# Keys of the neighbour search in two banks and half a pair ahead, and 24 instead of 16 half units of dense work beside the attention stage

**Trace summary.** The page is one execution under the profiler, slowest core; times in us unless marked ns, Lnnn a source line. Parts: engine busy times, 40 slices in busy tenths (PEclk is TensorE's granted clock), DMA queues, the critical chain, the costliest instruction groups (busy, mean ns, idle before and its releaser), DMA issues.

```text
span 1667.3 us, 14781 instructions
## 1 busy us (share of the span) xinstructions
PE 1007.8 (60%) x3848; PEld 574.9 (34%) x3848; DVE 1177.6 (71%) x1855; ACT 797.2 (48%) x1143; POOL 1061.4 (64%) x808
## 2 busy tenths in 40 slices
PE   1444545555555455444417888888888688888810
PEld 1433425344443454433413333333333222222200
DVE  4555568787789568799859999999999555555400
ACT  1223242423334222333326766666666588888700
POOL 7788788867676555700048787878780047777777
PEclk9755566555555655555557888878788789999955
DMA  3222323333333322232255666666575323333211
GB/s 77 59 69 61 73 56 83 86 77 73 81 76 73 72 60 61 63 68 56 51 114 123 158 149 163 157 161 153 142 173 141 98 66 81 81 81 80 67 18 18
DMA packets 141151, 150.07 MB, mean 90 GB/s; under 512 B 104595, under 2 KB 106727, under 8 KB 141070
## 3 DMA queue, kind: packets, MB, share of 16 engines
q1 hardware_dynamic: 102670, 123.36, 29.7%
q0 software_dynamic: 38400, 25.78, 8.7%
HBM read 90.93 MB, written 58.00 MB: 89 GB/s over the span
## 4 chain that ended last, share of the span: by engine, by line
PE 32%; DVE 30%; issue 17%; ACT 11%; POOL 7%; DMA 2%; SPq 1%; DVEq 0%; ACTq 0%
POOL out_dram L662 6%; PE psum_all L1676 4%; PE psum_all L1546 4%; PE psum_all L1706 4%; PE psum_all L1547 3%; ACT side L692 3%; DVE acc L1211 3%; PE psum_all L1741 3%; DVE match L1077 3%; ACT c1t L818 2%; PE psum_all L1695 2%; PE psum_all L1761 2%; DVE e_prod L1031 2%; DVE n_sum L1355 2%; DVE x1n L1352 2%
## 5 line engine op out<-in xcount | busy, mean ns | idle before, releaser
L651 POOL DMA_INDIRECT keep<-table,table_i x200 | 313.8, 1569 | 243.4 <-issue 243.4
L662 POOL DMA_INDIRECT out_dram<-keep,last_idx x200 | 240.4, 1202 | 163.5 <-DVE keep L1477 91.7
L637 POOL DMA_INDIRECT keep<-in_x_dram,src_i x200 | 246.6, 1233 | 134.7 <-DVE psum_all L1008 74.4
L640 POOL DMA_INDIRECT keep<-in_x_dram,dst_i x200 | 259.4, 1297 | 61.0 <-issue 61.0
L1546 PE MATMUL psum_all<-key_diff,side 100*125 100x126 f32 x400 | 126.3, 417 | 196.4 <-ACT side L692 190.9
L1077 DVE SCALAR_TENSOR_TENSOR match<-psum_all,src_key,count_row 125x125 f32<-125x125 f32 x200 | 55.3, 339 | 175.6 <-PE psum_all L1547 175.6
L1546 PEld LDWEIGHTS psum_all<-key_diff,side 100*125 100x125 f32 x400 | 100.7, 310 | 227.7 <-ACT side L692 195.1
L1676 PE MATMUL psum_all<-c1t,wc 96*64 96x500 f32 x336 | 139.2, 795 | 1.6 <-ACT c1t L818 1.6
L1706 PE MATMUL psum_all<-h1t,wc_bh 64*96 64x500 f32 x168 | 96.3, 654 | 49.1 <-ACT c1t L818 49.1
L818 ACT ACTIVATE c1t<-psum_all,bc 96x500 f32<-96x500 f32 x168 | 105.7, 667 | 40.8 <-PE psum_all L1706 39.0
L1522 PE MATMUL psum_all<-ident,wh 125*65 125x125 f32 x200 | 51.8, 411 | 118.5 <-DVE acc L1211 83.6
(11 more groups left out here) (199 smaller groups left out, 2523.3 us busy)
## 6 DMA issues: line engine op xcount, KB each, us to landing
xn<-in_x_dram SPq DMA_DIRECT2D x42, 480.0 KB
out_dram<-resn SPq DMA_DIRECT2D x42, 480.0 KB
src_b<-src_dram SPq DMA_DIRECT2D x25, 390.6 KB
decay<-decay_dram SPq DMA_DIRECT2D x25, 253.9 KB
last_dram<-last_t SPq DMA_DIRECT2D x50, 125.0 KB, 3.1
last_b<-last_dram SPq DMA_DIRECT2D x25, 250.0 KB, 5.9
same_b<-same_dram SPq DMA_DIRECT2D x25, 250.0 KB, 6.7
fill_dram<-fill SPq DMA_DIRECT2D x25, 250.0 KB, 4.4
```

What stands on the lines that cost most here:

```text
L637: pool.indirect_dma_start(out=keep[:, t, 0, :], out_offset=None, in_=x, in_offset=bass.IndirectOffsetOnAxis(ap=src_i[:, t:t + 1], axis=0)) ...
L640: pool.indirect_dma_start(out=keep[:, t, 1, :], out_offset=None, in_=x, in_offset=bass.IndirectOffsetOnAxis(ap=dst_i[:, t:t + 1], axis=0)) ...
L651: pool.indirect_dma_start(out=keep[:, t, 0, :], out_offset=None, in_=table, in_offset=bass.IndirectOffsetOnAxis(ap=table_i[:, t:t + 1], ax ...
L662: pool.indirect_dma_start(out=out, out_offset=bass.IndirectOffsetOnAxis(ap=last_idx[:, t:t + 1], axis=0), in_=keep[:, t, 0, :], in_offset= ...
```

**Starting point.**

| what | value |
|---|---|
| median of three runs | 1671.67 us |
| profiled execution, and its span | 1669.08 us, 1667.3 us |
| PE, DVE, ACT, POOL busy | 60%, 71%, 48%, 64% of the span |
| chain that ended last, by engine | PE 32%, DVE 30%, issue 17%, ACT 11%, POOL 7% |
| first sum over a pair's rows (L1008) in steps 3, 4 and 5 | 145.16, 182.60, 219.05 us |
| the same in steps 13 and 14 | 450.20, 481.71 us |
| the same in steps 17, 18 and 19 | 576.46, 613.70, 650.94 us |
| two `side` activations on ScalarE | 2.14 us |
| load of the first dense unit (xn) | 858.82 us |
| table gathers (L651), first and last start | 854.1, 1259.5 us |

**Reference program.**

```python
h = relu(layernorm(x))
# layer 0, attention: hw = h @ W
e = leaky_relu((hw @ att_src)[src] + (hw @ att_dst)[dst], 0.2)
alpha = softmax of e over the edges of one destination
x = x + tanh(segment_sum(alpha[:, None] * hw[src], dst) + bias)
# layer 1, messages
h = relu(layernorm(x))
m = gelu(gelu(concat(h[src], h[dst], edge_attr) @ W_m1 + b_m1) @ W_m2 + b_m2)
boxes = segment_sum(m, dst)
c = gelu(gelu(concat(h, boxes) @ W_c1 + b_c1) @ W_c2 + b_c2)
x = x + h + gelu(c @ W_c2 + b_c2)
```

**Modification.** The search's keys now go to bank 6 for the first half of a pair and to bank 3 for the second. TensorE writes the keys of a half while VectorE is at the half before (`keys_after`), and ScalarE makes the sides of pair q + 1 at the places where it made those of pair q; both have one call ahead of step 0. The half units of dense work give up bank 6: they share banks 4 and 5 in another order, and the turning of a unit waits for the result of the unit before. Their number goes from 16 to 24, so that steps 0 to 23 have one each, and the dense stage has 38 units instead of 42, in 19 trips instead of 21, with the same 25 fills.

```diff
--- before.py
+++ after.py
@@ -11,7 +11,7 @@
 SEARCH_AT = {0: (0, 1), 1: (2, 3), 2: (4, 5), 3: (6, 7), 4: (8, 9), 6: (10,), 7: (11,), 8: (12,), 9: (13,),
              11: (14,), 12: (15,), 13: (16,), 14: (17,), 16: (18, 19), 17: (20, 21), 18: (22, 23), 20: (24,)}
 STEPS = 28
-EARLY = 16
+EARLY = 24
 
 
 def gnn_two_layer_kernel(
@@ -746,15 +746,16 @@
                     act.wait_ge(az2_ps, d)
                 for q in range(2):
                     act.wait_ge(ac1_ps, 2 * d + q + 1)
-                    act.activation(c1at[:, q, :], psum[5 + q][0:HC, 0:UE], ACT.Gelu, bias=bc1[:, 0:1])\
+                    act.activation(c1at[:, q, :], psum[5 - q][0:HC, 0:UE], ACT.Gelu, bias=bc1[:, 0:1])\
                         .then_inc(ac1_ok, 1)
 
             def gelu_out_early(d):
                 act.wait_ge(az2_ps, d + 1)
                 if d >= 1:
                     act.wait_ge(aback_ps, d)
-                act.activation(g2at[:, :], psum[4][:, 0:UE], ACT.Gelu, bias=bc2[:, 0:1]).then_inc(ag2_ok, 1)
-
+                act.activation(g2at[:, :], psum[5][:, 0:UE], ACT.Gelu, bias=bc2[:, 0:1]).then_inc(ag2_ok, 1)
+
+            sides(0)
             for k in range(STEPS):
                 js, qs = ATTEND_AT.get(k, ()), SEARCH_AT.get(k, ())
                 if 1 <= k <= EARLY:
@@ -763,8 +764,8 @@
                     square_early(k)
                 if k < PAIRS:
                     square_edges(k)
-                if qs:
-                    sides(qs[0])
+                if qs and qs[0] + 1 < PAIRS:
+                    sides(qs[0] + 1)
                 if js and js[0] >= 1:
                     square_last(js[0] - 1)
                 if k < EARLY:
@@ -776,7 +777,8 @@
                 if k in chunk_at:
                     exps(chunk_at[k])
                 for q in qs[1:]:
-                    sides(q)
+                    if q + 1 < PAIRS:
+                        sides(q + 1)
                 if k < EARLY:
                     turned_early(k)
                     gelu_hidden_early(k)
@@ -1071,7 +1073,7 @@
                 dve.wait_ge(key_ps, half + 1)
                 if half >= 1:
                     dve.wait_ge(found_ok, half)
-                ps = psum[3][0:P, 0:TE * P1].rearrange("p (j d) -> p j d", d=P1)
+                ps = psum[6 - 3 * s][0:P, 0:TE * P1].rearrange("p (j d) -> p j d", d=P1)
                 for j in range(TE):
                     t = TP * q + TE * s + j
                     dve.scalar_tensor_tensor(out=match[:, j, :], in0=ps[:, j, 0:P], scalar=src_key[:, t:t + 1],
@@ -1141,7 +1143,7 @@
                     dve.wait_ge(avar_ok, d + 2)
                 elif d >= 1:
                     dve.wait_ge(d_ares, 32 * d)
-                dve.tensor_tensor(resa[:, :, :].rearrange("p j d -> p (j d)"), psum[5][0:P, :],
+                dve.tensor_tensor(resa[:, :, :].rearrange("p j d -> p (j d)"), psum[4][0:P, :],
                                   s1a[:, :, :].rearrange("p j d -> p (j d)"), ALU.add).then_inc(ares_ok, 1)
 
             mark = [0]
@@ -1535,14 +1537,14 @@
             def keys(q, s, chunks_before):
                 half = 2 * q + s
                 pe.wait_ge(side_ok, 2 * (q + 1))
-                if half >= 1:
-                    pe.wait_ge(match_ok, TE * half)
-                    pe.wait_ge(counts_ok, half)
-                if chunks_before:
+                if half >= 2:
+                    pe.wait_ge(match_ok, TE * (half - 1))
+                    pe.wait_ge(counts_ok, half - 1)
+                if s == 1 and chunks_before:
                     pe.wait_ge(weight_ok, chunks_before)
                 for i in range(TE):
                     e = slice((s * TE + i) * P, (s * TE + i + 1) * P)
-                    to = psum[3][0:P, i * P1:(i + 1) * P1]
+                    to = psum[6 - 3 * s][0:P, i * P1:(i + 1) * P1]
                     pe.matmul(to, side[0:RR, 0, e], key_diff[0:RR, 0, :], start=True, stop=False)
                     last = pe.matmul(to, side[0:RR + 1, 1, e], key_diff[0:RR + 1, 1, :], start=False, stop=True)
                 last.then_inc(key_ps, 1)
@@ -1588,6 +1590,7 @@
                 pe.wait_ge(ah1_ok, d + 1)
                 if d >= 1:
                     pe.wait_ge(ag2_ok, d)
+                    pe.wait_ge(ares_ok, d)
                 for i in range(TE):
                     last = pe.transpose(psum[4][:, i * P:(i + 1) * P],
                                         h1a[:, 2 * i:2 * i + 2, :].rearrange("p j d -> p (j d)"), ident[0:P, 0:P])
@@ -1595,26 +1598,30 @@
 
             def hidden_early(d):
                 pe.wait_ge(aturn_ok, d + 1)
-                if d >= 1:
-                    pe.wait_ge(ares_ok, d)
-                    pe.wait_ge(ac1_ok, 2 * d)
                 for q in range(2):
-                    pe.matmul(psum[5 + q][0:HC, 0:UE], wc1_bh[D:2 * D, :] if q else wc1_h[:, :],
+                    pe.matmul(psum[5 - q][0:HC, 0:UE], wc1_bh[D:2 * D, :] if q else wc1_h[:, :],
                               h1at[q * D:(q + 1) * D, :], start=True, stop=True).then_inc(ac1_ps, 1)
 
             def out_early(d):
                 pe.wait_ge(ac1_ok, 2 * d + 2)
                 for q in range(2):
-                    last = pe.matmul(psum[4][q * D:(q + 1) * D, 0:UE], wc2[:, :], c1at[:, q, :],
+                    last = pe.matmul(psum[5][q * D:(q + 1) * D, 0:UE], wc2[:, :], c1at[:, q, :],
                                      start=True, stop=True)
                 last.then_inc(az2_ps, 1)
 
             def back_early(d):
                 pe.wait_ge(ag2_ok, d + 1)
                 for i in range(TE):
-                    last = pe.transpose(psum[5][0:P, i * 2 * D:(i + 1) * 2 * D], g2at[:, i * P:(i + 1) * P], ident[:, :])
+                    last = pe.transpose(psum[4][0:P, i * 2 * D:(i + 1) * 2 * D], g2at[:, i * P:(i + 1) * P], ident[:, :])
                 last.then_inc(aback_ps, 1)
 
+            def keys_after(q, s, chunks_before):
+                if s == 0:
+                    keys(q, 1, chunks_before)
+                elif q + 1 < PAIRS:
+                    keys(q + 1, 0, chunks_before)
+
+            keys(0, 0, 0)
             for k in range(STEPS):
                 js, qs = ATTEND_AT.get(k, ()), SEARCH_AT.get(k, ())
                 c = chunk_at.get(k)
@@ -1622,7 +1629,7 @@
                 if c is not None:
                     logits_by_row(c, sum(len(SEARCH_AT[e]) for e in SEARCH_AT if e < k))
                 if qs:
-                    keys(qs[0], 0, chunks_before)
+                    keys_after(qs[0], 0, chunks_before)
                 if js:
                     turn_weighted(js[0], 0)
                 if c is not None:
@@ -1630,7 +1637,7 @@
                 if 1 <= k <= EARLY:
                     back_early(k - 1)
                 if qs[1:]:
-                    keys(qs[0], 1, chunks_before)
+                    keys_after(qs[0], 1, chunks_before)
                 if js:
                     turn_weighted(js[0], 1)
                 if c is not None:
@@ -1638,9 +1645,9 @@
                 if js:
                     project(js[0], 0)
                 if qs[1:]:
-                    keys(qs[1], 0, chunks_before)
+                    keys_after(qs[1], 0, chunks_before)
                 elif qs:
-                    keys(qs[0], 1, chunks_before)
+                    keys_after(qs[0], 1, chunks_before)
                 if k < EARLY:
                     turn_early(k)
                 if js:
@@ -1648,7 +1655,7 @@
                 if k < EARLY:
                     hidden_early(k)
                 if qs[1:]:
-                    keys(qs[1], 1, chunks_before)
+                    keys_after(qs[1], 1, chunks_before)
                 if js and js[0] >= 1:
                     turn_last(js[0] - 1)
                 if c is not None:
```

**Outcome.** Run time went down by 8.1%.

The changed kernel takes 1535.93 us (median of four, 1534.4 to 1537.51); the kernel before, run beside it, took 1671.16 us (1670.05 to 1675.0). The ratio is 0.9187, 95% interval 0.9167 to 0.9207: 135 us less.

A forecast was written before the change was run, and what follows sets the result against it. The prediction took the attention stage as bound differently by step: VectorE's 175.6 us of key waits on TensorE, the gathers' pace, VectorE's work. Attention about 84 us and dense 36 us shorter: 1671.7 - 84 - 36 = 1552 us, range 1525 to 1585.

The forecast's parts named there:

- the single bank: Attention stage: one bank of keys, refilled only after being read, makes VectorE wait 175.6 us; nearly all of it goes.
- a fresh side: Attention stage: 2.1 us on ScalarE, often ahead of the refill of the bank of keys.
- The first five steps: Attention steps 0 to 4: fall to the gathers' pace or slightly above, about 25 us each; 60 us less.
- Steps 6 to 9 and 11 to 14: Attention stage: from 31.5 us to about 28 us each, with some 26 us of VectorE work; 28 us less.
- Steps 16 to the end of the stage: Steps 16 to 18 lose about 12 us each, step 20 about 7 us: 43 us; added work counts against this.
- eight half units: Steps 16 to 23: 5 us of added VectorE work each, 40 us, where VectorE becomes the bound.
- a full TensorE: Steps 16 to 18: keys, weights, projection and half unit in one step nearly fill TensorE; 7 us on top.
- The dense stage: Four of 42 units go, 25 fills stay over fewer trips; about 9 us off each unit, 36 us.
- The half units as a gain: Eight more half units: 40 us added in steps 16 to 23, 36 us off the dense stage.

**Why the prediction was right, and where its terms were off.**

The main cause of the 135 us is that VectorE no longer waits for the search's keys: 175.6 us of such waits became none, while its busy time stayed (1177.6 and 1179.8 us). Of these, 31.5 us came back as longer waits for gathered rows (4.6 to 36.1 us) and 8.8 us as longer waits for the attention's projection (7.4 to 16.2 us), which leaves 135 us. The new search without the additional half units took 1533.65 us against 1535.93 us for the whole change, so it carries all of the gain. The time forecast was 1552 us, within a range of 1525 to 1585; faster was right, and the measured time lies 16 us lower.

- **What bound the stage before.** That keys and sides, issued only when VectorE was about to compare, held it back was right. The forecast first named the single bank, and often a fresh side ahead of it; the weight was the other way round. Some 153 of the 175.6 us lay ahead of the first halves of pairs, which need a fresh side. With two banks but sides and keys at their old places the kernel took 1677.98 us, 171.5 us of key waits left, and TensorE stood idle for the side with a bank free. With keys ahead in one bank it took 1602.84 us. With both it took 1535.93 us. The old search with the same 24 half units took 1683.55 us. So being ahead brings 81 us, and the second bank another 67 us on top of it; by itself the bank brought 5.6 us, with intervals that overlap. The bank's share does not show as a wait for keys: in one bank, the keys waited 7.05 us at the head of TensorE's queue in a step, and VectorE waited 66.5 us in all for the projection behind them (16.2 us with two banks). The Trainium skill, PSUM — Partial Sum Buffer, section Engine vs sequencer instructions, says that matmuls start and complete in program order; by that rule the projection can't pass the keys, and the trace agrees: TensorE waited 7.05 us with the projection behind.
- **The first five steps, forecast 60 us shorter, at the pace of the gathers.** Measured 66 us: 186.1 us became 119.8 us, 24.0 us a step, against 23.7 us that the gathers need. Right. What was missed is the step behind them: step 5, which searches nothing, had been 17.95 us long when the gathers ran far ahead of VectorE, and took 24.51 us, as its rows had not yet landed. The two together give 60 us.
- **Steps 6 to 9 and 11 to 14, forecast 28 us shorter.** Measured 41 us (248.6 to 207.3 us). Here is most of the miss. The forecast took VectorE's work in such a step as 26 us, 82% of 31.5 us, and left 2 us of waits above it. The 82% came from a stretch of 40 us, longer than a step, that holds the long key wait of only one. Cut at the step's own start and end, the work is 24.6 us in both kernels, and a step came out at 25.9 us, so both parts were too large. One such step before, the same one after, and below them step 17 after (us, then busy us of PE, PEld, DVE, ACT and POOL, granted clock, DMA share, GB/s):

```profile
450.20:481.71 31.51, 19.08 (x78) 14.85 (x76) 24.62 (x52) 11.25 (x16) 21.06 (x16) 0.50 0.34 79
360.58:386.58 26.00, 19.11 (x79) 14.77 (x78) 24.63 (x50) 11.30 (x17) 21.06 (x16) 0.57 0.41 97
469.75:499.56 29.81, 22.56 (x115) 18.84 (x114) 28.75 (x68) 13.36 (x18) 24.01 (x20) 0.66 0.46 107
```

- **Steps 16 to the end of the stage: 43 us less from key waits, 40 us more from eight half units, 7 us for a full TensorE.** Forecast +4 us, measured +0.8 us, but the near hit is luck: two misses cancel. The search alone took 36 us off this part (315.5 to 279.4 us), not 43. Steps 16 to 18 and 20 did lose 45 us, but step 19, which searches nothing, grew by 7.9 us, as VectorE had caught up with the gathers and waited 7.8 us for rows. The half units then put 37 us on, not 47: they filled that wait, and the 7 us for TensorE did not show. Steps 16 to 18 came out at 29.8 us each; in step 17 TensorE was busy for 22.56 us and VectorE for 28.75 us.
- **The dense stage, 36 us shorter.** Measured 36.5 us. Right, with the fills left in.
- **The half units as a gain.** Taken together, the forecast gave eight half units +40 us ahead and -36 us behind, next to nothing; with 16 instead of 24 of them the new search took 1533.65 us, and with 24 in the old search the kernel took 1683.55 us against 1674.46 us. VectorE does this work at either place, and both places are full of VectorE work (28.75 of 29.81 us in step 17, 37.39 of the 40 us from 800 us). In the old search they even cost 9 us: the waits for keys, which depend on VectorE's own progress, moved along (174.3 us of them) and hid nothing, and there was no wait for gathered rows in step 19 for a half unit to fill.
- **Whether the gathers hold the new kernel.** The chain that ended last gives 21% of the span, some 320 us, to the gathers of the first stage. With 112 of the 400 replaced by 14 plain loads of other rows the kernel took 1506.87 us and the stage ended 24.0 us earlier. VectorE's waits for landed rows (36.1 us) were near what came off, and the chain's share was not.

How the gain of being ahead divides between sides made earlier and keys made earlier was not tried.

**What to carry to other kernels.**

Here a consumer that waited for another engine was freed by moving the whole sequence ahead of it (ScalarE's sides and TensorE's keys). The second buffer was then needed so that the work made ahead did not block what stood behind it in TensorE's queue. The buffer alone brought 5.6 us, being ahead alone 81 us, both together 148 us. After such a change look for the wait in the other rows of the same queue, not only in the row that was to be emptied. Work moved from one stage to another gains only if the engine that does it has idle time there which does not depend on its own progress: count that engine's time at both places. To read a step's work from a profile whose steps repeat, cut the stretch at the steps' own bounds: a stretch of another length can hold one wait too few or too many.

**What the runs showed that was not expected.**

- Two engines can be almost level without adding up. In the kernel after GpSimd issued gathers without a stop to 636 us while VectorE was 82% to 97% busy in every stretch of 40 us from 80 us to 640 us but one (74%), and taking 28% of these gathers away moved the end of the stage by 24.0 us of 756.
- A switch of ScalarE between the sides and a square root costs 1.30 us in the kernel after, from the load's start to the activation's:

```profile
132.57 2.13 ACT L692 ACTIVATE side<-src_b,head_bias 100x1000 f32<-100x1000 f32 x2
134.72 1.28 ACT L736 ACT_TABLE_LOAD   x1
136.02 0.30 ACT L736 ACTIVATE stda<-vara,ln_eps 125x8 f32<-125x8 f32 x1
```

The Trainium skill, ScalarE: Activation LUTs, section What ACT_TABLE_LOAD costs, has about 1.28 us for the load and 1.38 us for a drain with it; the load agrees, but no drain shows between these three rows, and the 1.30 us measured here decides.
